# First stage of an attention kernel: two lanes moved half a round apart

### What is the reference?

```python
x = x + 0.5 * ffn(layernorm(x))          # top-2 of 8 experts, rank 16
y = layernorm(x)
q, k, v = (y @ W.T for W in (Wq, Wk, Wv))
rp = sinusoids(-(L-1) .. L-1) @ Wr.T     # positions: 2L-1 of them
AC = (q + u_bias) . k ;  BD = rel_shift((q + v_bias) . rp)
x = x + softmax((AC + BD) * scale) @ v
x = x + 0.5 * ffn(layernorm(x))
```

```python
def _L0_ffn_ref(x, Wg, A, B):
    topw, sel = jax.lax.top_k(xs @ Wg, 2)
    cw = sum(one_hot(sel) * softmax(topw))
    return einsum((xs @ A) * cw, B)
```

### What does the change do?

The first stage is written anew; the operations on the data and their sizes stay. The stage is now a list of phases. In phase 0 lane 0 does its first feed-forward half, with the 16 position tiles between its steps. In each later phase one lane does the feed-forward half and second norm of a group while the other projects the group before; the last phase only projects. DVE puts the projecting lane's next first norm at the end of its list for a phase. The positions use four banks, four `proj` buffers and six part buffers of lane 1 where they used one of each lane. x is loaded in five parts, and the weights have semaphores by use. The loops over the rounds are unrolled.

```diff
...
+            PB = LB[1]
+            X_PARTS = ((0, 1), (1, 2), (2, 4), (4, 6), (6, 8))
+            x_loaded = [sem(f"x_loaded{i}") for i in range(len(X_PARTS))]
+            w_proj_loaded, wr_loaded = sem("w_proj_loaded"), sem("wr_loaded")
             pos_loaded = [sem(f"pos_loaded{i}") for i in range(2)]
+            pos_projected, pos_proj_out = sem("pos_projected"), sem("pos_proj_out")
+            pos_part1, pos_rest1, pos_part2, pos_part3 = (sem(f"pos_{n}") for n in ("part1", "rest1", "part2", "part3"))
+            pos_stored = LS[1]["stored"]
             block = c1.enter_context(nc.Block())
 
-            assert LANES == KT
+            assert LANES == KT == 2 and NPI == 16
+            PHASES = [((0, 0), None)]
+            for n in range(ROUNDS):
+                PHASES += [((1, n), (0, n)), ((0, n + 1) if n + 1 < ROUNDS else None, (1, n))]
...
+                load_x(0)
+                sp.dma_start(wr_sb[:, :, :], wr_t.rearrange("(k p) n -> p k n", p=P)).then_inc(wr_loaded, 16)
                 load_pos(0)
+                sp.dma_start(w_in_sb[:, :, :], w_in.rearrange("(k p) n -> p k n", p=P)).then_inc(w_loaded, 16)
+                for dst, src in ((ident_sb, ident), (w_out_sb, w_out), (iota_sb, iota)):
+                    sp.dma_start(dst.ap(), src).then_inc(w_loaded, 16)
                 load_pos(1)
-                for dst, src in ((w_in_sb, w_in), (wq_sb, wq_t), (wk_sb, wk_t), (wv_sb, wv_t)):
-                    sp.dma_start(dst[:, :, :], src.rearrange("(k p) n -> p k n", p=P)).then_inc(w_loaded, 16)
-                for dst, src in ((w_out_sb, w_out), (ident_sb, ident), (fold_sb, fold), (iota_sb, iota)):
-                    sp.dma_start(dst.ap(), src).then_inc(w_loaded, 16)
+                load_x(1)
+                for dst, src in ((wq_sb, wq_t), (wk_sb, wk_t), (wv_sb, wv_t)):
+                    sp.dma_start(dst[:, :, :], src.rearrange("(k p) n -> p k n", p=P)).then_inc(w_proj_loaded, 16)
+                sp.dma_start(fold_sb.ap(), fold).then_inc(w_proj_loaded, 16)
...
-                for b in range(NB):
-                    sp.dma_start(x_all[:, b * NI:(b + 1) * NI, :], x[b].rearrange("(n p) d -> p n d", p=P))\
-                      .then_inc(x_loaded, 16)
+                        sp.dma_start(bias_sb[:, i, :], b.rearrange("(k p) -> p k", p=P)).then_inc(w_proj_loaded, 16)
...
                     if c + 2 < NPC:
-                        for S in LS:
-                            sp.wait_ge(S["projected"], c + 1)
+                        sp.wait_ge(pos_projected, (c + 1) * KT)
                         load_pos(c + 2)
-                def stores(lane, b, q, n):
+                        if c % 2 == 0:
+                            load_x(2 + c // 2)
+                    for m in range(KT):
+                        i = c * KT + m
+                        sp.wait_ge(pos_part3, i + 1)
+                        sp.dma_start(pos_parts[:, m * P:(m + 1) * P, c * BANK:(c + 1) * BANK].rearrange("s r n -> r s n"),
+                                     PB["part"][:, i % NSPLIT]).then_inc(pos_stored[i % NSPLIT], 16)
...
+                def order(first, second):
+                    for which in (first, second, first, second, second, second, first, second, first, second, second):
+                        next(which, None)
+                    finish(first)
+                    finish(second)
+                pe.wait_ge(wr_loaded, 16)
+                items = iter(range(NPI))
+                def some(number):
+                    for _ in range(number):
+                        pos_item(next(items))
+                first = ffn(0, 0)
+                some(2)
+                pe.wait_ge(w_loaded, 16 * 4)
+                for number in (2, 4, 2, 6):
+                    next(first)
+                    some(number)
+                finish(first)
+                pe.wait_ge(w_proj_loaded, 16 * 6)
+                for a, b in PHASES[1:]:
+                    order(ffn(*a) if a is not None else iter(()), project(*b))
...
+                    for half in range(2):
+                        for i in (2 * half, 2 * half + 1):
+                            act.wait_ge(S["projected"], n * NPJ + (i + 1))
+                            act.copy(B["proj"][:, i, :], B["bank"][(2, 3, 0, 1)[i]][:, :]).then_inc(S["proj_out"], 1)
+                        for j in range(2 * KT) if half == 0 else range(2 * KT, NSPLIT):
+                            i = j % KT + (KT if j >= 2 * KT else 0)
+                            act.wait_ge(S["proj_out"], n * NPJ + (i + 1))
+                            act.wait_ge(S["stored"][j], stored_by(lane, j, n))
+                            act.activation(B["part"][:, j, 0, :], B["proj"][:, i, :], ACT.Identity,
+                                           scale=1.0 if j < 2 * KT else -1.0,
+                                           bias=bias_sb[:, j // KT, i:i + 1] if j < 2 * KT else 0.0)\
+                                .then_inc(S["part1"], 1)
                         yield
...
+                def order(first, second):
+                    for which in (first, second, first, second, first, second, first, second):
+                        next(which, None)
+                    finish(first)
+                    finish(second)
+                for S in LS:
+                    act.wait_ge(S["v_padded"], 2)
+                root(act, LB[0], LS[0], 1)
+                items = iter(range(NPI))
+                def some(number):
+                    for _ in range(number):
+                        i = next(items)
+                        pos_copy(i)
+                        if i:
+                            pos_part(i - 1)
+                first = ffn(0, 0)
+                some(2)
+                for number in (4, 3, 3):
+                    next(first)
+                    some(number)
+                finish(first)
+                root(act, LB[1], LS[1], 1)
+                some(4)
+                pos_part(NPI - 1)
+                act.wait_ge(w_proj_loaded, 16 * 6)
+                for a, b in PHASES[1:]:
+                    order(ffn(*a) if a is not None else iter(()), project(*b))
...
+                def first_norm(lane, n):
+                    g = group_of(lane, n)
+                    dve.wait_ge(x_loaded[[i for i, (a, b) in enumerate(X_PARTS) if a <= g < b][0]], 16)
+                    yield from layer_norm(dve, LB[lane], LS[lane], n * NSTEP, 2 * n + 1, x_tile(lane, n), LS[lane]["normed"])
+                def gates(lane, n):
+                    return ffn_dve_normed(dve, LB[lane], LS[lane], n, n * NSTEP, x_tile(lane, n), y_tile(lane),
+                                          LS[lane]["x_one_stored"])
+                def second_norm(lane, n):
+                    S = LS[lane]
+                    wait_apart(dve, S["y"], (n + 1) * TG)
+                    yield from layer_norm(dve, LB[lane], S, n * NSTEP + FFN_STEPS, 2 * n + 2, y_tile(lane), S["normed2"])
...
+                def order(a, b):
+                    up, rest = (gates(*a) if a is not None else iter(())), rests(*b)
+                    for _ in range(GATE_STEPS):
+                        next(up, None)
+                    for _ in range(3):
+                        next(rest)
+                    finish(up)
+                    after = second_norm(*a) if a is not None else iter(())
+                    next(rest)
+                    next(after, None)
+                    next(rest)
+                    next(after, None)
+                    finish(rest)
+                    finish(after)
+                    if b[1] + 1 < ROUNDS:
+                        finish(first_norm(b[0], b[1] + 1))
+                dve.wait_ge(w_loaded, 16 * 4)
+                items = iter(range(NPI))
+                def some(number):
+                    for _ in range(number):
+                        pos_rest(next(items))
+                finish(first_norm(0, 0))
+                some(2)
+                up = gates(0, 0)
+                for _ in range(GATE_STEPS):
+                    next(up)
+                some(5)
+                finish(up)
+                after = second_norm(0, 0)
+                next(after)
+                some(1)
+                finish(after)
+                some(2)
+                after = first_norm(1, 0)
+                next(after)
+                some(1)
+                finish(after)
+                some(5)
+                dve.wait_ge(w_proj_loaded, 16 * 6)
+                for a, b in PHASES[1:]:
+                    order(a, b)
...
+                for i in range(NPI):
+                    parts_2_and_3(PB, pos_rest1, pos_part2, pos_part3, i, i % NSPLIT)
+                for _, second in PHASES:
+                    if second is not None:
+                        lane, n = second
+                        for j in range(NSPLIT):
+                            S = LS[lane]
+                            parts_2_and_3(LB[lane], S["rest1"], S["part2"], S["part3"], n * NSPLIT + j, j)
...
```

(163 more changed lines are left out.)

51 lines of the change are left out of this document (22 added, 29 removed).

### What does the profiler show before the change?

The page is one execution under the profiler, slowest core; times in us unless marked ns, Lnnn a source line. Parts: engine busy times, 40 slices in busy tenths (PEclk is TensorE's granted clock), DMA queues, the critical chain, the costliest instruction groups (busy, mean ns, idle before and its releaser), DMA issues. The chain is left out here.

```text
span 3206.9 us, 110520 instructions
## 1 busy us (share of the span) xinstructions
PE 2906.8 (91%) x40768; PEld 2051.1 (64%) x40768; DVE 2634.9 (82%) x5042; ACT 2496.0 (78%) x3850; POOL 2310.1 (72%) x4135
## 2 busy tenths in 40 slices
PE   4655479999999999998999999999999999999955
PEld 1444237777777676776777776777767777777645
DVE  2555149899999899997999998999989999999976
ACT  2333368898888898987888898988888889889732
POOL 3333388888888878887878888888878888888800
PEclk8777679999999999999999999999999999999977
DMA  6233678888888878887888888888888888888831
GB/s 201 86 111 111 137 204 224 224 229 229 227 231 222 231 214 228 222 230 194 227 220 227 227 227 220 228 226 224 225 222 223 227 227 226 228 225 222 214 123 53
DMA packets 290222, 657.31 MB, mean 205 GB/s; under 512 B 189473, under 2 KB 256929, under 8 KB 272289
## 3 DMA queue, kind: packets, MB, share of 16 engines
q0 software_dynamic: 190960, 526.89, 62.1%
q1 hardware_dynamic: 98736, 123.38, 13.2%
HBM read 77.19 MB, written 46.14 MB: 38 GB/s over the span
## 5 line engine op out<-in xcount | busy, mean ns | idle before, releaser
L663 POOL DMA_DIRECT2D score<-score x3999 | 2178.4, 548 | 512.4 <-ACT score L902 442.3
L900 ACT COPY score<-pos_bank 128x512 f32<-128x512 f32 x2048 | 1104.2, 597 | 305.1 <-PE pos_bank L776 303.1
L910 ACT ACTIVATE score<-score,low 128x1024 f32<-128x1024 f32 x1024 | 1197.0, 1170 | 36.3 <-DVE low L963 30.2
L972 DVE COPY prob_t<-pt_bank 128x512 f32<-128x512 f32 x1792 | 1162.2, 684 | 7.9 <-PE pt_bank L842 4.0
L842 PE MATMUL pt_bank<-ident_sb,score 128*128 128x128 f32 x8192 | 1085.4, 275 | 10.8 <-issue 6.5
L842 PEld LDWEIGHTS pt_bank<-ident_sb,score 128*128 128x128 f32 x8192 | 953.5, 142 | 218.2 <-DVE prob_t L972 47.2
L963 DVE CUSTOM_DVE_ANT_0 score<-ac_bank,score 128x1024 f32<-128x1024 f32 x512 | 627.1, 1225 | 245.4 <-PE ac_bank L828 126.7
L776 PE MATMUL pos_bank<-pos,qv 96*32 96x512 bf16 (+15 forms) x12160 | 661.2, 317 | 49.9 <-DMA qv<-qv_parts 42.8
L963 DVE CUSTOM_DVE_ANT_0 score<-ac_bank,score,low 128x1024 f32<-128x1024 f32 x512 | 657.2, 1284 | 56.4 <-PE ac_bank L828 47.6
L856 PE MATMUL acc_bank<-prob_t,vs 128*32 128x128 f32 x16384 | 663.5, 279 | 3.5 <-issue 3.4
L828 PE MATMUL ac_bank<-ks,qu 96*128 96x512 bf16 x2048 | 623.9, 386 | 24.7 <-DVE low L963 24.4
(11 more groups left out here) (95 smaller groups left out, 995.6 us busy)
## 6 DMA issues: line engine op xcount, KB each, us to landing
score<-score POOLq DMA_DIRECT2D x3937, 129.5 KB, 5.1
pos<-pos_parts SPq DMA_DIRECT2D x96, 128.0 KB, 8.5
qv<-qv_parts SPq DMA_DIRECT2D x192, 64.0 KB, 7.2
ks<-k_parts SPq DMA_DIRECT2D x192, 64.0 KB, 7.3
qu<-qu_parts SPq DMA_DIRECT2D x192, 64.0 KB, 7.1
v_heads<-v_sb SPq DMA_DIRECT2D x8, 1024.0 KB, 7.3
vs<-v_heads SPq DMA_DIRECT2D x32, 256.0 KB, 8.0
pos_parts<-part SPq DMA_DIRECT2D x16, 384.0 KB, 3.0
```

The source lines that it names most:

```text
L663: pool.dma_start(shifted(odd, s, groups, 0), shifted(odd, s, groups, QUAD - 1 - s))\
L900: act.copy(score[:, at + f, c * BANK:(c + 1) * BANK], ring(m)[:, :]).then_inc(pos_out, 1)
L910: act.activation(cols, cols, ACT.Exp, bias=low[:, slot(k), NH - 1:NH], scale=-1.0)\
L972: dve.tensor_copy(prob_t[:, c, :], PT[c % 2][:, :]).then_inc(copied, 1)
```

### How long did it take before?

| | us |
|---|---|
| median of three runs | 3204.23 (3195.94 to 3205.73) |
| the profiled execution's time | 3208.71 |
| its span | 3206.9 |
| mean granted TensorE clock | 0.948 of full |
| PE busy | 2906.8 (91%) |
| DVE busy | 2634.9 (82%) |
| ACT busy | 2496.0 (78%) |
| POOL busy | 2310.1 (72%) |
| issue of the last store of the first stage | 363.46 |

### What did the forecast say?

The first stage was taken as bound by a chain of dependent steps, with no engine full. Its terms 60 + 217 + 25 = 302 us end it 61 us earlier, giving 3143 us for the kernel, range 3112 to 3182 us.

### Faster or slower?

New time over old: 0.9727, so faster.

The kernel now takes 3116.99 us (median, 3113.58 to 3119.72), against 3204.98 us before (3195.94 to 3210.38) in the same comparison: a ratio of 0.9727, 95% interval 0.9711 to 0.9743, or 88 us less. The profiled execution has a span of 3115.6 us, 91.3 us less than before.

| us | before | after | earlier by |
|---|---|---|---|
| last store of the first stage issued | 363.46 | 288.04 | 75.4 |
| first matmul of the attention stage | 384.46 | 304.80 | 79.7 |
| span | 3206.9 | 3115.6 | 91.3 |

A forecast was written before the change was run, and what follows sets the result against it.

The forecast's parts named there:

- The main cause: First stage: both lanes stand at the same step, so each engine waits for the other's answer; stage ends 61 us earlier.
- A phase of 31 us: First stage after phase 0: 19 to 20 us of DVE work a group plus 11 us of waits; 217 us for seven.
- The 72 us a round: First stage before the change: four rounds behind the positions, (363.5 - 75.4) / 4 = 72 us each, 36 us a group.
- Phase 0 of 60 us: Start of first stage: first feed-forward half hidden beside the positions; better overlap of loads and stores brings 60 us, not less.
- The last phase: End of first stage: the last projection alone with its splits and stores takes about 25 us.
- Nothing behind it gives this back: Behind the first stage: nothing gives back the 61 us by which that stage ends earlier.
- The way to end slower: First-stage phases: fixed order makes lanes wait in turn, 33 us plus some 12 us each; kernel 3241 us; chance of slower 0.03.

### Why was the prediction right, and where it was not?

The prediction said: the first stage is a chain of dependent steps and not a sum of work, since both lanes ask the same engine at once; set half a round apart, so that in each phase one lane does its feed-forward half while the other projects, one lane's projection fills the other's waits; the stage gets 61 us shorter and the kernel takes 3143 us (3112 to 3182). Measured: the stage got 75.4 us shorter and the kernel takes 3116.99 us.

**The main cause holds.** The stage got shorter because the lanes no longer wait for the same engine at once: the offset of the lanes, with the order of the lists that goes with it, is the largest part. With positions, buffers and loads as in the changed kernel, but apart from the feed-forward half, and the lanes in step, the stage issued its last store at 347.4 us; with the lanes half a round apart, and the engines' lists ordered for it, at 308.0 us. That is 39.4 of the 75.4 us. In the steady stretch a group of 512 tokens takes 28.4 us where it took 35.5, and PE is idle for 9.9 us of it where it was 14.7: its waits of 4.73 us for the gated tiles and of 6.75 us for the second norm, each in both lanes at once, are gone. PE's work fell too, from 20.8 to 18.5 us a group, at a granted clock of 0.80 in place of 0.76; the prediction did not have that. Hiding the first feed-forward half beside the positions gave 20.0 us more, and more position buffers with x loaded in parts gave 15.4 us (this comparison leaves these two parts together). Unrolling the loops alone gave 0.6 us of the stage and a ratio of 1.0005 (0.9985 to 1.0024).

**A phase of 31 us was mis-sized.** A phase was put at 19 to 20 us of DVE's work and 11 us of its waits. It takes 28.4 us in the steady stretch and 27.6 us on average over seven (PE's transposes start at 71.29 us in the first and at 264.53 us in the last). DVE's work was 18.7 us and its waits 9.7. They are where the prediction had them: the next norm ends DVE's list and PE waits 10.05 us for it, DVE waits 5.83 us for the matmuls behind it, and then 1.92 us for the feed-forward output. Seven phases took 193 us, not 217: the largest error of the sum. (The 72 us a round that the estimate of DVE's work started from held the end of the stage too; the rounds were 68.9 and 70.9 us.)

**Phase 0 of 60 us was mis-sized the other way.** PE began the first phase at 71.3 us. The prediction counted on loads and stores that overlap better, and put no term for a load that waits behind stores. The better overlap came where the positions run alone: with all positions first and the feed-forward half behind them, the last position tile's work on DVE ended at 57.4 us. Beside the feed-forward half SyncE's list holds the next load of positions behind stores, these wait for DVE's splits, and the splits stand behind the gates; PE waited 29.6 us for positions in all. With the stores issued one chunk later these waits were 13.8 us and the first phase began at 59.1 us. The Trainium skill, "TensorE: Matmul & The Clock Gate", section on the array's architecture, calls the queues of ScalarE and VectorE strict FIFO. The trace agrees in a short stretch: DVE stood idle for 15.0 us ahead of the feed-forward output in phase 0, until 47.9 us, and for the last 3.6 us of them the next position tile lay ready (ACT ended its part at 44.3 us), but DVE took it up only at 51.0 us. For the rest of the 15 us no split was ready.

**The last phase** was put at 25 us and took 23.5 (264.5 to 288.0 us). Together: 60 + 217 + 25 = 302 us forecast, 71.3 + 193.2 + 23.5 = 288.0 us measured. So the 14 us between them are two errors of opposite sign, 24 us in the phases against 11 us in phase 0; that they partly cancel is luck. Another 13 us of the gain came from behind the stage, where the prediction had none, and the measured 3116.99 us lies near the lower end of its range.

**"Nothing behind it gives this back" held for the change, but the time behind the stage did not stay put.** The medians differ by 88 us, of which 75.4 are in the first stage and some 4 in the loads up to the first matmul of attention. The rest lies in code that was not touched. The attention stage took 2713 to 2737 us in eight profiles of six kernels that share it, 2722.7 us before and 2713.2 us after in the two profiles compared. The executions of one kernel in one comparison spread by 5 to 25 us, so 8 to 13 us of the 88 are not shown to be the change's own. But the changed kernel had the shortest attention stage both times (2713.2 and 2716.4 us), and its gain repeated (88.0 us and, in a second comparison, 89.3 us); why was not found. With the position stores issued one chunk later the first stage ended 8.3 and 8.7 us earlier still, and the median was no lower in either comparison (3121.46 against 3120.99 us side by side). There something behind the stage may have given the time back; the runs do not part this from spread.

**The way to end slower did not come.** It had a phase cost the sum of two halves and crossed waits, 45 us. A feed-forward half alone took 25.3 us and a projection alone held PE for 15 us, but a phase of both took 28.4 us.

### What carries over to other kernels?

When two lanes run in step and no engine is full, look for the engine that idles in both lanes at once; putting the lanes half a round apart fills those waits with no work saved, and what is left is the chain through the last item of each engine's list. An item that another engine needs next should not stand behind one that waits: here loads behind stores cost 8 us of a stage. And a gain of 8 us in one stage is read from that stage's own end, but it is not yet a gain of the kernel: here the total showed nothing of it in two comparisons.

### What was not expected of the hardware?

- The attention stage, same code and data sizes, took 2713.2 to 2737.2 us in eight executions. PE is busy for 97 to 98% of it. Between the shortest and the longest, 11 us are idle time of PE and 13 us the same 39808 matmuls taking longer; single waits of up to 7.4 us, for which the profile names no other engine, are part of the idle time.
- Four normed tiles of the same size took DVE 1.38 us with POOL idle and 3.57 us with POOL splitting. The total of DVE's work in the stage hardly moved, though (167.7 us before, 166.1 us after): the splits with a bias fell from 1214 to 863 ns each and the first norm's tiles from 822 to 460 ns, while the second norm's tiles rose from 411 to 884 ns. That POOL's work moved from beside the ones to beside the other fits this, but is not shown beyond one phase.
